# A four-layer graph network: the order of VectorE's stages and the ring of scaled rows in the opening dense pass

**Profile.** How to read it: one execution, slowest core, us unless ns; L and a number is a source line. 1 busy time by engine, 2 the same in 40 slices (tenths; PEclk the granted TensorE clock), 3 DMA queues, 4 the chain that set the end, 5 groups by cost and what they waited for, 6 DMA issues and landing times.

```text
span 4840.9 us, 57283 instructions
## 1 busy us (share of the span) xinstructions
PE 3015.5 (62%) x10425; PEld 1693.7 (35%) x10425; DVE 3359.8 (69%) x14285; ACT 2535.1 (52%) x6095; POOL 1826.0 (38%) x1864
## 2 busy tenths in 40 slices
PE   3666666666666665555773243676455577688886
PEld 1333333333333333222441242333344344233332
DVE  5666666666666667885998864699677599666665
ACT  2566556656666563444774122577677477433332
POOL 6777500000000002556750177771255675023333
PEclk7767767777777776676996566899677799899998
DMA  3455422222222223442541475353333344212221
GB/s 91 139 160 179 157 92 92 83 88 92 92 83 87 92 79 124 125 144 89 151 138 64 151 237 154 114 157 109 108 131 134 107 151 137 80 59 65 67 66 42
DMA packets 236232, 545.94 MB, mean 113 GB/s; under 512 B 45857, under 2 KB 102894, under 8 KB 235986
## 3 DMA queue, kind: packets, MB, share of 16 engines
q1 hardware_dynamic: 174386, 418.89, 25.9%
q0 software_dynamic: 61600, 124.68, 9.2%
HBM read 289.21 MB, written 261.51 MB: 114 GB/s over the span
## 4 chain that ended last, share of the span: by engine, by line
PE 43%; DVE 27%; issue 13%; ACT 8%; POOL 5%; DMA 2%; DVEq 1%; SPq 0%; ACTq 0%; POOLq 0%
PE PS L1118 40%; DVE st L682 10%; POOL t L572 5%; DVE BUF L826 4%; DVE mv L691 3%; PE PS L1133 3%; ACT BUF L1389 3%; ACT BUF L1411 1%; ACT BUF L1493 1%; ACT BUF L1403 1%; DVE nwt L871 1%; DVE rs L873 1%; DVE BUF L888 1%; ACT gring L1534 1%; DVE BUF L755 1%
## 5 line engine op out<-in xcount | busy, mean ns | idle before, releaser
L572 POOL DMA_INDIRECT t<-BUF,sci x600 | 620.8, 1035 | 2119.7 <-issue 1661.6
L1411 ACT ACTIVATE BUF<-BUF,nm,rs 128x128 f32<-128x128 f32 x1184 | 471.3, 485 | 671.9 <-PE PS L1118 662.7
L1118 PE MATMUL PS<-BUF,whT 128*128 128x512 f32 x1476 | 726.4, 630 | 66.6 <-DVE BUF L912 58.6
L1133 PE MATMUL PS<-ident,BUF 128*128 128x128 f32 x2952 | 440.6, 295 | 497.9 <-DMA BUF<-t 124.9
L1118 PE MATMUL PS<-bias,ones 3*128 3x512 bf16 x492 | 265.8, 540 | 740.3 <-DVE BUF L826 595.6
L1118 PE MATMUL PS<-BUF,ident 128*128 128x512 f32 x884 | 588.6, 795 | 163.0 <-ACT BUF L1389 163.0
L537 POOL DMA_INDIRECT S<-t,srci x600 | 578.8, 965 | 189.0 <-issue 184.1
L682 DVE BATCH_NORM_STATS2 st<-BUF 128x6 f32<-128x128 f32 x2952 | 604.5, 276 | 16.3 <-DMA BUF<-in_x_dram 3.8
L1133 PEld LDWEIGHTS PS<-ident,BUF 128*128 128x128 f32 x2952 | 354.6, 150 | 698.0 <-issue 390.4
L682 DVE BATCH_NORM_STATS2 st<-PS 128x6 f32<-128x128 f32 x1384 | 290.6, 282 | 444.0 <-PE PS L1118 436.0
L1389 ACT ACTIVATE BUF<-BUF,nm,rs 128x128 f32<-128x128 f32 x984 | 394.7, 481 | 221.5 <-DVE nm L867 221.1
(11 more groups left out here) (207 smaller groups left out, 4907.0 us busy)
## 6 DMA issues: line engine op xcount, KB each, us to landing
t<-BUF SPq DMA_DIRECT2D x97, 520.0 KB, 2.6
BUF<-in_x_dram SPq DMA_DIRECT2D x97, 512.0 KB, 3.9
t<-BUF SPq DMA_DIRECT2D x97, 512.0 KB, 2.9
BUF<-t SPq DMA_DIRECT2D x97, 512.0 KB, 4.5
out_dram<-BUF SPq DMA_DIRECT2D x97, 512.0 KB, 5.1
BUF<-xs SPq DMA_DIRECT2D x75, 512.0 KB, 4.9
xs<-BUF SPq DMA_DIRECT2D x75, 512.0 KB, 6.0
BUF<-keep_d SPq DMA_DIRECT2D x50, 512.0 KB, 6.4
```

The lines of the kernel that those rows point to most:

```text
L572: g_.indirect_dma_start(out=table[:, :], out_offset=bass.IndirectOffsetOnAxis(ap=sci[:, g * n + j:g * n + j + 1], axis=0), in_=rows(r)[:, ...
L1118: return te.matmul(o, a, b, start=start, stop=stop)
L1133: ins = te.transpose(o[:, j, :], source[:, j, :], ident[:, :])
L1411: ins = s.activation(dest[:, j, :], source[:, j, :], ACT.Identity, bias=nm1[:, r, j:j + 1], scale=rs1[:, r, j:j + 1])
```

**Timings so far.**

- time, median of 3: 4839.99 us (4836.7 to 4845.15)
- the profiled execution's own time: 4842.8 us
- span of its profile: 4840.9 us
- TensorE (matmul) busy: 3015.5 us, 62%
- VectorE busy: 3359.8 us, 69%
- ScalarE busy: 2535.1 us, 52%
- GpSimd busy: 1826.0 us, 38%
- mean granted TensorE clock: 0.776 of full speed
- the chain that ended last: TensorE 43%, VectorE 27%, issue 13%, ScalarE 8%

**Reference program.**

```
x: 100000 x 128 float32; src, dst: 25000 edges, sorted by dst
edge_index = jnp.stack([src, dst])
x = _layernorm(x + _L0_gnn_ref(x, src, dst, W, gamma, beta), axis=-1)   # _layernorm(relu(segment_sum(x[src]) @ W.T) + x) * gamma + beta
x = _layernorm(x + _L1_gnn_ref(x, W, attn_w, src, dst), axis=-1)        # attention over the edges of each dst, 0 without edges
x = _layernorm(x + _L2_gnn_ref(x, src, dst, gamma, beta, W_self, W_neigh, b), axis=-1)
      # hn = layernorm(x) * gamma + beta;  hn @ W_self + (mean of hn[src]) @ W_neigh + b
x = _layernorm(x + _L3_gnn_ref(x, edge_index, edge_type_9, 100000, ...), axis=-1)   # messages, then a GRU cell, first 50000 rows
...
```

**Change tried.** VectorE's list gets a new order: `third` and its statistics (lag 6) stand ahead of bn1 and bn2, and bn2 comes last; gamma moves ahead of the lag-4 stages. ScalarE's list takes the root for `third` first and the roots for the sum last. The scaled rows (xn) get a ring of four places where they had two: two places as before, and two more in the buffer at M_, which this pass did not use. So xn of block g waits for the sum of block g-4 where it waited for that of g-2. No instruction of an engine is added or taken away.

```diff
+        def xn_ring(r):
+
+            return ring(A_, r) if r < 2 else ring(M_, r)
...
-            XN = lambda r: ring(A_, r % 2)
+            XN = xn_ring
             O3 = lambda r: ring(A3_, r)
...
             pipeline(dve, q.steps, [
                 (1, rc_stage(q, "rc1", "sq1", sd1, rs1)),
                 (1, nm_stage(q, "nm1", "rc1", mv1, rs1, nm1)),
+                (7, rc_stage(q, "r3", "sq3", sd2, rs2)),
+                (7, nm_stage(q, "nm2", "r3", mv3, rs2, nm2)),
+                (2, gamma),
                 (4, inverse),
                 (4, shift),
                 (4, factors),
-                (7, rc_stage(q, "r3", "sq3", sd2, rs2)),
-                (7, nm_stage(q, "nm2", "r3", mv3, rs2, nm2)),
-                (2, gamma),
-                (3, bn_stage(q, "bn2", st2, lambda r: wide(2 * (r % 2)), lambda g, r: q.done("y", g))),
-                (3, ag_stage(q, "ag2", "bn2", st2, mv2)),
+                (6, third),
+                (6, bn_stage(q, "bn3", st3, O3, lambda g, r: q.done("x3", g))),
+                (6, ag_stage(q, "ag3", "bn3", st3, mv3)),
                 (0, bn_stage(q, "bn1", st1, lambda r: ring(X_, r), lambda g, r: q.moved("ldx", g, r))),
                 (0, ag_stage(q, "ag1", "bn1", st1, mv1)),
-                (6, third),
-                (6, bn_stage(q, "bn3", st3, O3, lambda g, r: q.done("x3", g))),
-                (6, ag_stage(q, "ag3", "bn3", st3, mv3))])
+                (3, bn_stage(q, "bn2", st2, lambda r: wide(2 * (r % 2)), lambda g, r: q.done("y", g))),
+                (3, ag_stage(q, "ag2", "bn2", st2, mv2))])
...
-                    ins = mm(yo, ident[:, :], ring(A_, r % 2)[:, a, :], False, True)
+                    ins = mm(yo, ident[:, :], xn_ring(r)[:, a, :], False, True)
...
             def xn(g, r):
                 act.wait_ge(*q.done("nm1", g))
-                if q.old(g, 2):
-                    act.wait_ge(*q.done("y", g - 2))
-                rows_by(ring(A_, r % 2), ring(X_, r), g, r, "xn")
+                if q.old(g):
+                    act.wait_ge(*q.done("y", g - R))
+                rows_by(xn_ring(r), ring(X_, r), g, r, "xn")
...
                 (7, x3),
+                (6, root(q, "sq3", "ag3", sd2, var(mv3))),
                 (0, root(q, "sq1", "ag1", sd1, var(mv1))),
-                (3, roots),
-                (6, root(q, "sq3", "ag3", sd2, var(mv3)))])
+                (3, roots)])
```

**Predicted.** The opening pass was to be bound by its fullest engine, VectorE: 12.9 us a block plus 0.6 for waits, 13.5; 98 x (17.92 - 13.5) = 433 us off 4840 gives 4407, rounded to 4400, range 4340 to 4530.

**Effect.** Run time went down by 9.9%.

The changed kernel takes 4361.66 us (median of 4, 4356.37 to 4362.91); the kernel before, measured beside it, 4838.34 us. The ratio is 0.9011 with a 95% interval of 0.8995 to 0.9027: 9.9% faster, 477 us.

The account below looks back on a forecast made before the run.

Parts of the forecast that it names:

- TensorE's turn: In the opening dense pass before the change, TensorE's matmuls, product with `wsc` then sum, run for 10.6 to 11.9 us.
- two waits leave the path: Opening pass: TensorE's 6.22 us wait for the multiply-add and ScalarE's 6.82 us wait for the sum two blocks back go.
- bound by its fullest engine: Opening pass after the change: busy time a block is VectorE 11.3 us, ScalarE 10.8, TensorE 11.6; VectorE reaches 12.9 with extras.
- The forecast block: One of 98 blocks of the opening pass was to take 13.5 us after the change, against 17.92 before.
- VectorE's busy time and gaps: VectorE's 11.3 us busy a block in the opening pass, plus about 0.8 us of gaps between dependent instructions.
- stall: VectorE's stall at every fourth block of the opening pass, 3.35 us, or 0.84 us a block.
- waits that will show: 0.6 us a block added in the opening pass for waits that will now show.
- TensorE's clock: With less idle time in the opening pass, TensorE's granted clock, 0.72 before, was expected to be no lower.
- The way in which it could have been slower: The sum's late statistics delay roots and normalised rows, closing a three-engine loop: 18.1 us a block, 4858 us; slower, chance 0.02.

**Why the prediction was right.**

It said 4400 us, 4340 to 4530, faster with a chance of 0.96. Measured: 4361.66 us.

**The main cause: TensorE and VectorE no longer take turns.** Before, four blocks took 71.67 us, 17.92 each: TensorE's product and sum, then VectorE's sum statistics, x statistics and multiply-add, 6.98 us in one of them. The prediction put TensorE's turn at 10.6 to 11.9 us; in those four blocks it was 10.62, 11.91, 9.31 and 11.26 us, which changes nothing in its sum, since that starts from the 17.92. After, VectorE's block boundaries at the loop's end stand at 711.48 and, 16 blocks on, at 922.14 us: 13.17 each. (17.92 - 13.17) x 98 = 466 us of the 477. That it is the place of the multiply-add that counts was shown by moving only the sum's statistics back ahead of it. The turns came back, 11.49 and 4.67 us, and with them 293 us: 4654.85 us. What the new places of gamma and of the statistics of x are worth each was not measured.

**The ring is needed, though the ring alone does nothing.** The prediction said that two waits leave the path, TensorE's for the multiply-add and ScalarE's for the sum two blocks back, and did not say what either is worth alone. With the ring of four alone the kernel took 4838.36 us, as before (ratio 0.9995, 0.9986 to 1.0005), though it freed ScalarE from a wait that totalled 662.7 us in the pass: in the kernel before that wait was not on the path. With the orders alone it took 4560.03 us. So the orders alone give 280 us and the ring 198 us on top of them: once the multiply-add is out of the way, the next loop in line is sum, scaling, copy, product and sum, 14.93 us a block in the mean of eight, and it runs through the ring of two.

**VectorE bounds the pass now, as forecast, with TensorE and ScalarE close behind.** The step was that the pass is then bound by its fullest engine. With 1.31 us a block added to VectorE, and a stall at the loop's end that happened to be shorter by 0.14 us a block, the kernel took 111 us more, 1.13 of those 1.17 us a block. With 0.94 us a block taken off VectorE's multiply by gamma, and a stall shorter by 0.23, it took only 67 us less, 0.68 of 1.17. So more work on VectorE costs nearly its full length, and less work gives back a little over half: after five of the nine loop ends between 640 and 1100 us a chain through TensorE and ScalarE already ends last in the changed kernel:

```profile
922.05 0.05 DVEq L84
...
927.12 10.68 PE PS L1122 x28
937.80 0.89 PE PS L1137 x8
...
939.63 1.91 ACT BUF L1457 x6
```

These are pieces of the chain that ended last in the kernel after: VectorE's branch at the loop's end, then 10.68 us of product and sum on TensorE, its turning of tiles, and ScalarE's rows. VectorE's own work in those blocks is hardly shorter: the four blocks from this loop end take 52.27 us (922.14 to 974.41), 0.8 more than four of its blocks inside the loop (11.70 us each) and the stall.

**The terms of the sum.** The forecast block was 13.5 us: VectorE's busy time and gaps 12.1, stall 0.84, and 0.6 for waits that will show. A block inside the loop takes 906.03 - 894.33 = 11.70 us from one gamma to the next. The stall is 4.44 us at each loop end (35.5 us in 8 times between 700 and 1100 us), 1.11 a block, where 3.35 us was carried over from before; why it is longer was not settled (last section). That leaves 13.17 - 11.70 - 1.11 = 0.36 us for waits. The busy term was 0.4 us too high, the stall 0.27 too low, the waits 0.24 too high; they cancel in part and leave 0.33 us a block against the forecast 13.5, or 32 us of the 45 by which the sum, 4407 us, was too high. The rest lies mostly at the start and the end of the pass, which 98 equal blocks leave out: the pass lost 482 us and the blocks 466. That the point, 4400, missed by only 38 us is owed in part to that cancelling and to rounding down.

**TensorE's clock.** The prediction held that the clock would be no lower. The granted clock rose from 0.72 to 0.82 in the 300 us from 700, and TensorE's busy time per block fell from 11.6 to 227.90/22.8 = 10.0 us. The kernel after shows both of its levels (1.2 and 2.4 GHz) in the product's matmuls, in order of time:

```profile
910.59 2.08 PE L1122 MATMUL PS<-wsc,BUF 128*128 128x128 f32 x8
...
927.63 2.08 PE L1122 MATMUL PS<-wsc,BUF 128*128 128x128 f32 x8
...
939.79 0.38 PE L1122 MATMUL PS<-bias,ones 3*128 3x512 bf16 x1 [1.11 <-ACT BUF L1407]
940.11 1.16 PE L1122 MATMUL PS<-wsc,BUF 128*128 128x128 f32 x8
```

The first two groups come behind 2.08 and 5.50 us of idling and take 2.08 us, at a granted clock of 0.51 and 0.50, the lower level; the third comes behind 1.11 us of idling and takes 1.16 us at a granted clock of 1.00. The Trainium skill, "TensorE: Matmul & The Clock Gate", section "HAM oscillation — how this bites in real kernels", describes a kernel in which every group of matmuls stands behind a long wait for a DMA and so starts at the lower clock; the group behind 5.50 us agrees, with VectorE in the place of the DMA. The clock looks like a consequence here, since TensorE idles less; how much of the 477 us it carries was not measured apart. Where the chain runs through VectorE alone, as in the blocks of 11.70 us, the clock sets nothing.

**The way in which it could have been slower** was a longer loop through the sum's late statistics, roots and normalised rows. It did not close: in the whole pass TensorE waited for those rows once, 4.8 us. What remains of it is ScalarE's order. With the roots of the sum's statistics ahead of the other root the kernel took 51 us more (4412.89 us), because VectorE then stood 0.8 us longer at the start of a block, in three blocks of four.

**What to carry to other kernels.**

When two engines take turns on the chain of waits, look for the stage whose input is ready before the other engine's turn ends, and put it first in its engine's list; what only later stages want goes last. Then ask which loop is next in length: a buffer ring that is worth nothing on its own (4838 us) was worth 198 us once the order was changed, so a second change should be tried on top of the first, not only by itself. The largest wait of one engine for another, here ScalarE's 662.7 us, need not be on the path.

**What the runs showed of the hardware that was not expected.**

VectorE's stall at the end of the loop has no fixed length, for nearly the same program. Its mean between 700 and 1100 us was 3.35 us before (20.1 us in 6 times) and 4.44 after (35.5 in 8); with VectorE's order as before and the ring alone it was 4.9 (29.6 in 6), and with gamma on one tile of eight 3.5 (28.1 in 8). Within the run after it went from 6.97 us, at the loop end at 286.5 us, down to 3.57 at 1078.7. So neither VectorE's order nor the pace of the blocks decides its length, and what does was not found. The Trainium skill, "Runtime: NRT & Kernel Launch", section "Instruction fetch mechanics", says that a taken branch to a target that is no longer held makes the engine fetch it before it goes on. The trace is in line with that. The DMA queues of the kernel after in the stall before 922.14 us, from 917.4 to 922.1 us, with packets, MB and share:

```profile
q14 instruction: 2, 0.02, 1.6%
```

Queue 14 is one that carries instructions, in packets of 8 KB. In each of the nine stalls that end between 640 and 1100 us two of its packets start, in the 5 us ahead of each stall none, and none in the last 1.5 us of it. It is the same in 7 stalls before, 7 with the ring alone and 10 with gamma on one tile. With the second set of statistics one of the two packets starts in the 5 us ahead and one in the stall, which was 3.9 us. So instructions are fetched while VectorE stands, at each loop end. That this fetch is what it waits for is likely and not shown: no run here changed the length of the loop body.

A second set of eight statistics behind a first costs VectorE 1.31 us, less than the 1.63 us of its row. Rows of one engine overlap at their ends: the first set ends at 881.39 us and the second starts at 881.31, the second ends at 882.94 and the aggregates start at 882.86. And the aggregates then no longer wait 0.16 us for the last of the statistics.
